# Two orders of work on TensorE: ring refills around the scores in a first attention, projection slots ahead of the scores in a second

**Trace summary.** How to read it: one execution, slowest core, us unless ns; L and a number is a source line. 1 busy time by engine, 2 the same in 40 slices (tenths; PEclk the granted TensorE clock), 3 DMA queues, 4 the chain that set the end, 5 groups by cost and what they waited for, 6 DMA issues and landing times.

```text
span 2251.8 us, 63580 instructions
## 1 busy us (share of the span) xinstructions
PE 1907.7 (85%) x28767; PEld 1104.6 (49%) x28767; DVE 1886.4 (84%) x1977; ACT 1610.7 (72%) x1610; POOL 44.7 (2%) x25
## 2 busy tenths in 40 slices
PE   1577777783685999999999999999999999999986
PEld 0211221211343566666666666666666666666664
DVE  6877877746787888998998998898899899899965
ACT  2313555572344888888888888888888888889970
POOL 0300000004000000000000000000000000000000
PEclk9757999996797999999999999999999999999997
DMA  4000000001010000000000000000000000000000
GB/s 147 0 0 1 1 1 1 1 1 64 15 48 1 2 2 3 2 3 2 2 2 2 2 2 2 3 2 2 2 2 2 2 2 2 2 3 3 2 2 10
DMA packets 8439, 19.82 MB, mean 9 GB/s; under 512 B 1250, under 2 KB 5892, under 8 KB 7916
## 3 DMA queue, kind: packets, MB, share of 16 engines
q1 hardware_dynamic: 7480, 11.53, 1.7%
q10 hardware_dynamic: 692, 4.24, 0.5%
HBM read 15.24 MB, written 0.52 MB: 7 GB/s over the span
## 4 chain that ended last, share of the span: by engine, by line
PE 51%; ACT 21%; DVE 20%; issue 7%; DMA 1%; DVEq 1%; SPq 0%; ACTq 0%
PE S L1149 18%; ACT probs L784 7%; ACT arena L784 6%; DVE probs L1384 5%; PE A L1166 5%; PE A L904 4%; PE A L940 4%; PE A L1170 4%; PE A L1168 4%; ACT arena L782 3%; ACT arena L787 3%; DVE xhat L1698 2%; PE A L818 1%; PE A L1083 1%; DVE arena L1695 1%
## 5 line engine op out<-in xcount | busy, mean ns | idle before, releaser
L1149 PE MATMUL S<-arena 64*128 64x512 f16 x4896 | 633.1, 378 | 50.0 <-ACT arena L784 14.2
L1695 DVE SCALAR_TENSOR_TENSOR arena<-arena 128x2048 f16<-128x2048 f32 x204 | 467.5, 2292 | 95.0 <-ACT arena L787 95.0
L1166 PEld LDWEIGHTS A<-arena 128*128 128x128 bf16 x4896 | 444.8, 98 | 98.5 <-issue 70.2
L1166 PE MATMUL A<-arena 128*128 128x65 f16 x4896 | 478.5, 193 | 5.9 <-DVE xhat L1698 4.5
L1168 PE MATMUL A<-arena 128*128 128x64 f16 x4896 | 476.6, 192 | 0.0
L1168 PEld LDWEIGHTS A<-arena 128*128 128x128 bf16 x4896 | 447.6, 98 | 5.9
L782 ACT ACTIVATE arena<-S 128x1024 f32<-128x1024 f32 x408 | 396.1, 1024 | 25.6 <-PE S L1149 15.5
L787 ACT ACTIVATE arena<-arena 128x2048 f32<-128x2048 f32 x204 | 390.0, 1912 | 6.5
L1149 PEld LDWEIGHTS S<-arena 64*128 64x128 f16 x4896 | 190.8, 94 | 326.9 <-ACT probs L784 74.4
L634 ACT ACTIVATE arena<-S 128x1024 f32<-128x1024 f32 x208 | 200.7, 1023 | 170.8 <-PE S L927 170.8
L1384 DVE TENSOR_REDUCE probs<-A 128x1 f32<-128x416 f32 (+1 forms) x338 | 260.6, 809 | 73.5 <-PE A L904 67.1
(11 more groups left out here) (234 smaller groups left out, 2444.1 us busy)
## 6 DMA issues: line engine op xcount, KB each, us to landing
arena<-in_ctx_t ACTq DMA_DIRECT2D x1, 3328.0 KB, 15.4
arena<-in_ew SPq DMA_DIRECT2D x16, 193.0 KB, 2.4
arena<-in_w SPq DMA_DIRECT2D x1, 2560.0 KB, 9.2
probs<-in_w ACTq DMA_DIRECT2D x1, 576.0 KB, 4.3
xres<-in_x SPq DMA_DIRECT2D x1, 512.0 KB, 5.9
arena<-in_wo SPq DMA_DIRECT2D x1, 512.0 KB, 3.6
arena<-in_we SPq DMA_DIRECT2D x1, 512.0 KB, 4.7
out_x<-xres SPq DMA_DIRECT2D x1, 512.0 KB, 3.2
```

What stands on the lines that cost most here:

```text
L1149: last = nc.tensor.matmul(S4[:, 2 * half + a, :], k[rows, keys], q[rows, p % 2, n], start=(i == 0), stop=(i == 2))
L1166: nc.tensor.matmul(o, p_hi, v1[:, t, a, D1:VW], start=(t == 0 and q % 3 == 0 and a == 0), stop=False, skip_group_check=True)
L1695: nc.vector.scalar_tensor_tensor(out=plow1[g % 2], in0=w, scalar=EXP_LO, in1=hi, op0=ALU.max, op1=ALU.subtract).then_inc(low_done, 1)
```

**Timings so far.**

- time, median of 3 runs: 2255.18 us (2253.67 to 2255.51)
- profiled execution, own time: 2253.59 us
- its span: 2251.8 us
- PE busy: 1907.7 us (85%)
- DVE (VectorE) busy: 1886.4 us (84%)
- ACT (ScalarE) busy: 1610.7 us (72%)
- chain of waits: PE 51%, ACT 21%, DVE 20%, issue 7%
- mean granted TensorE clock: 0.951

**Reference program.**

```python
x = x + xattn0(layernorm(x), ctx, ctx, mask)   # 16 heads of 8, softmax over the keys that the mask leaves
x = x + moe0(layernorm(x))                     # 16 experts, top 4
x = x + xattn1(layernorm(x), ctx)              # 16 heads of 64, scores clipped to +-11, softmax
x = x + moe1(x)                                # 8 experts, top 2

# xattn1
kv = layernorm(ctx) @ Wkv;  k, v = split(kv);  q = layernorm(x) @ Wq
attn = clip(q @ k.T * 64**-0.5, -11, 11)
out = softmax(attn) @ v @ Wo + bo
```

**Change tried.** In the first attention a step's refills are cut in two: the first half runs ahead of the scores of the next step, the second half between these scores and the values product. In the second attention the projection slot of step g runs ahead of the scores of step g+2 and no longer behind them. No instruction is added or removed.

```diff
                     for t in range(WT):
+                        start = first + count * min(t, steps) // steps
+                        end = first + count * min(t + 1, steps) // steps
+                        middle = (start + end) // 2
+                        for e in range(start, middle):
+                            fill(e)
                         if WT * n + t + 1 < WT * UNITS:
                             wscore(WT * n + t + 1)
-                        for e in range(first + count * min(t, steps) // steps, first + count * min(t + 1, steps) // steps):
+                        for e in range(middle, end):
                             fill(e)
                         wvalues(WT * n + t)
                 fill(len(ring) - 1)
@@
             for g in range(GROUPS):
-                if g + 2 < GROUPS:
-                    scores1(g + 2)
                 for n in slots_at.get(g, ()):
                     pe.wait_ge(proj_done, n)
                     project1(n)
+                if g + 2 < GROUPS:
+                    scores1(g + 2)
                 pv1(g)
```

**Effect.** New time over old: 0.9624, so faster.

| | before | after |
|---|---|---|
| time, median | 2254.43 us (2253.51 to 2255.51) | 2169.68 us (2168.62 to 2170.38) |
| ratio, 95% interval | | 0.9624 (0.9607 to 0.9640) |
| span of the profiled execution | 2251.8 us | 2168.6 us |
| first attention, first to last exponential (L634) | 188.3 to 515.1: 326.8 us | 189.1 to 488.3: 299.2 us |
| second attention, first to last read of the scores in odd steps (L782) | 739.5 to 2173.5: 1434.0 us | 711.6 to 2087.7: 1376.1 us |

The kernel became 84.8 us faster. The first attention gave 27.6 us of it and the second 57.9 us; together that is 85.5 us. The spans of the two profiled executions differ by 83.2 us, so the rest of the kernel took 2 us more there, which is less than the runs of one kernel lie apart.

A forecast was written before the change was run, and what follows sets the result against it. The prediction took both attention stages to be held by loops across engines, not by one engine's work. 2255 - 26 - 50 = 2179 us, taken as 2183 us with VectorE and TensorE nearly full; range 2148 to 2218 us.

The forecast's parts named there:

- The first attention: VectorE's maxima over the ring: splitting the refills breaks TensorE's 1.46 us block, 0.25 us less idle in 104 steps, 26 us.
- The second attention: Two-step periods with a projection slot: projection first ends ScalarE's evacuation wait of 0.60 to 0.68 us; net gain 50 us.
- the forecast of 6.66 us: Second attention's period with a slot: 6.06 us without one plus 0.60 us of ScalarE's evacuation work, down from 7.06 us.
- The size: Second attention: 0.40 us in each of 178 periods, 71 us, less 1.5 us at each of 14 query slots, 21 us.
- the loss at the odd slots: Second attention, 14 query slots next to another slot: the second holds back scores while VectorE finishes the first, 1.5 us each.
- The other side: Second attention: projection delays scores 0.65 us, ScalarE loses 0.3 us per period, first attention gains nothing: 2305 us; slower 0.08.
- The sum: Whole kernel: 2255 - 26 - 50 = 2179 us, taken as 2183 us because VectorE and TensorE are nearly full.

**Why the prediction was right.**

**The first attention: right.** The forecast was that splitting the refills (the products that TensorE puts into a ring of two entries for VectorE's maxima) breaks a block of 1.46 us (values product 1.06, scores 0.40) in which TensorE refills nothing while VectorE runs dry, worth 0.25 us in each of 104 steps, 26 us. That part alone took 28.5 us off (2226.56 us against 2255.07). VectorE's idle time before its maxima fell from 73.5 to 45.0 us, and in a typical step from 0.58 to 0.25 us. With all refills ahead of the scores, so that the block is whole again at its new place, the kernel took 2253.78 us, as before. So the length of the block was the cause and not the moment of the scores. Both factors of the forecast were off, and the errors partly cancelled: the last of the eight units has no refills in its steps and the seventh has them in 10 of its 13, so 88 steps gained 0.32 us each, and not 104 steps 0.25 us.

**The second attention: right in its cause.** Here a period is two steps, and most periods carry one slot: a projection for the next pair of heads on TensorE, which ScalarE then evacuates (copies out of PSUM). The forecast was that ScalarE's evacuation waits 0.60 to 0.68 us for a projection that TensorE computes behind the scores, and that this wait lengthens the period from 6.66 to 7.06 us. The main cause of the measured outcome is this wait. With TensorE's order untouched and ScalarE's evacuation put between the two halves of the following exponentials, the kernel took 2183.88 us, 71 us less than before, and an ordinary period came to 6.645 us; with TensorE's order changed it was 6.647 us. Before, it was 7.071 us. One wait, taken away in two ways, gives the same period.

**Why it stops at 6.65 us: the number met, for another reason.** The forecast took a period without a slot, 6.06 us, and added the 0.60 us that ScalarE works on the evacuation. But ScalarE's work is not what is left. In the kernel after, ScalarE still stands 0.39 us for scores in an ordinary period, while TensorE is busy 6.57 us of 6.57 and ScalarE 6.14. With the evacuation between the halves TensorE is again busy 6.57 us of 6.57. Before, it was busy 6.84 us of 7.08, and some of that were scores stretched from 1.47 to 1.73 us while their second half waited for ScalarE. So what a slot costs now is its projection on TensorE, which takes 0.65 to 0.76 us until the next work starts there; without a slot it is busy 5.98 us of a period of 6.05. The 0.54 us between the mean periods with and without a slot (6.65 and 6.11 us) is close to the forecast 0.60 us by chance, and so the forecast of 6.66 us was partly luck. No run made TensorE's work shorter; that it is the limit is read from the traces.

The size: forecast were 0.40 us in each of 178 periods, 71 us, less 21 us at 14 query slots (projections of queries, each in an odd step, right behind another slot), 50 us net. The 128 ordinary periods gained 0.424 us each, 54.3 us. The 51 periods at and just behind the 17 slots in odd steps (14 query slots and three last value slots; the forecast counted only the former) gained 3.6 us together, where 0.424 us each would have been 21.6 us. So 18 us were given back, near the 21 us forecast, but as 17 slots of 1.06 us each and not 14 of 1.5 us: here too two errors partly cancelled. Net 57.9 us.

**How the loss at the odd slots arises: right in kind, mixed in form.** The forecast was that the second of two neighbouring slots holds the scores back while VectorE finishes the first. In the kernel after, this is a row of TensorE's timeline:

```profile
973.82 0.39 PE L818 MATMUL A<-arena 128*128 128x512 f16 x1 [1.15 <-DVE arena L1683]
```

TensorE stands 1.15 us ahead of a query projection until VectorE has finished the slot before (L1683), and the scores stand behind it. But the period with the odd slot did not grow against before (9.08 to 8.60 us); the one behind it did (6.27 to 7.05 us), where the kernel before had caught up. Putting only the odd slots back behind the scores changed nothing (2170.24 us): the wait of TensorE for VectorE went to the next slot (27.7 us in all from 800 to 1940 us, up to 1.7 us at a time, against 23.7 us). In the two kernels with all slots behind the scores, the one before and the one with the evacuation between the halves, the period behind the odd slot is 6.27 and 6.21 us; where even slots stand ahead of them it is 7.05 and 7.23 us. This is the main part of the 12.6 us by which the kernel with the evacuation between the halves is better than the reordering of the second attention alone.

**The other side.** The strongest case against the forecast was that the projection delays the scores so that ScalarE runs dry at each slot, at 0.3 us a period; 2305 us was given for it, though 2255 and 53 us make 2308. Part of it did happen. ScalarE's idle time before its reads of the scores in odd steps rose from 25.6 to 92.4 us, 0.39 us in an ordinary period. But its waits for a projection ahead of the evacuations fell by more, from 139.1 to 31.1 us, and the evacuation and the next exponentials now follow the long exponential of 1.91 us without a gap. So ScalarE's idle time partly moved to the scores, and the balance was still a gain of 0.42 us a period.

**The sum.** 2179 us was the sum of the terms; 4 us were added for VectorE and TensorE being nearly full, and 2183 us was forecast. Measured were 2169.7 us, 13 us below: about 2 us from the first attention, 8 us from the second, and the 4 us of the addition, for which nothing in the runs speaks: that TensorE is full is already in the 6.65 us.

**How the limit was found.** The Trainium skill's page Perfetto Trace Analysis says in its section Identifying the Most-Contended Engine that improvement should start at the engine with the highest occupancy, but that TensorE is to be judged by its useful operations and the busy share of its weight loads, as matmul busy time says little on the distance to its peak. By that rule VectorE (84% of the span) comes ahead of TensorE (weight loads 49%). Here the measurement differs: after the change TensorE is the engine without a gap (6.57 us of 6.57, with weight loads busy 4.16 us of them), and the wait worth taking away stood on ScalarE, the least busy of the three at 72%: without it the kernel took 71 us less. How far TensorE is from its peak no run here shows. The section Optimization Strategy of the same page says to take the gaps of the engine and find the semaphore and the instruction that end them. The trace agrees where this is done on ScalarE: two of its gaps, of 0.60 and 0.68 us, are both ended by a projection.

**What to carry to other kernels.**

Where three engines hand work round in a loop, read one period of each and look for a short wait that recurs on the engine in the middle of the loop: it can be paid in every period, even if that engine is the least busy (0.6 us of ScalarE here cost 0.42 us in each of 128 ordinary periods). The period that is left is set by whichever engine then has no gap, here TensorE at 6.57 us, and a sum over the engine that waited need not give it. Before the producer is reordered, see whether the waiting engine has an independent piece that can stand in the gap: here that gave 71 us and the reordering 59 us, because a projection ahead of the scores makes them wait as well whenever the projection itself has to wait. Where one engine feeds a ring that another empties, look for the longest stretch of the feeder without a refill: split such stretches, and do not merely shift them (1.46 us shifted gave nothing, split into 1.06 and 0.40 it gave 28 us).
